# Keys and maxima ahead of the masked queries in the first half of step 1 of a vision tower

**Trace summary.** The page is one execution under the profiler, slowest core; times in us unless marked ns, Lnnn a source line. Parts: engine busy times, 40 slices in busy tenths (PEclk is TensorE's granted clock), DMA queues, the critical chain, the costliest instruction groups (busy, mean ns, idle before and its releaser), DMA issues.

```text
span 200.9 us, 8950 instructions; the slowest of 8 cores (193.8 to 200.9 us)
## 1 busy us (share of the span) xinstructions
PE 174.8 (87%) x3938; PEld 141.7 (71%) x3938; DVE 137.7 (69%) x305; ACT 115.1 (57%) x245; POOL 112.9 (56%) x137
## 2 busy tenths in 40 slices
PE   6689987789789698899967959998999999998991
PEld 5679865568688577587755748876887688886670
DVE  0003776456434649797997748995998978999872
ACT  2012753845667468987673717966786775871220
POOL 8200355720221126675782747999996988882922
PEclk9999996999969979999996999999999999999998
DMA  6999600000000050212100723203132001000002
GB/s 120 248 327 329 224 0 3 5 5 0 3 0 3 0 160 3 55 55 57 43 16 9 236 104 109 77 34 108 55 108 55 3 3 55 8 3 3 3 3 59
DMA packets 6053, 13.54 MB, mean 67 GB/s; under 512 B 1144, under 2 KB 1664, under 8 KB 5888
## 3 DMA queue, kind: packets, MB, share of 16 engines
q1 hardware_dynamic: 5584, 12.09, 19.8%
q10 hardware_dynamic: 432, 0.88, 1.8%
HBM read 12.67 MB, written 0.30 MB: 65 GB/s over the span
## 4 chain that ended last, share of the span: by engine, by line
PE 60%; DVE 11%; POOL 9%; issue 6%; ACT 6%; DMA 5%; ACTq 1%; POOLq 0%; DVEq 0%
PE proj L314 24%; PE scb L456 7%; PE valb L486 5%; DMA xpix<-in_pixels 5%; POOL maxdiag L1236 4%; PE scb L446 4%; PE valb L474 4%; PE proj L386 4%; PE mxb L435 4%; ACT VP L755 2%; POOL h L1213 2%; DVE rowmax L943 2%; PE proj L589 2%; DVE rsum L956 2%; PE valb L589 1%
## 5 line engine op out<-in xcount | busy, mean ns | idle before, releaser
L1236 POOL TENSOR_TENSOR maxdiag<-rowmax,ct 128x288 bf16<-128x288 f32 x72 | 47.8, 684 | 58.9 <-DVE rowmax L943 58.5
L943 DVE TENSOR_REDUCE rowmax<-mxb 128x8 f32<-128x288 f32 x72 | 29.6, 452 | 19.4 <-PE mxb L435 19.1
L956 DVE RECIPROCAL rsum<-valb 128x144 f32<-128x144 f32 x35 | 36.8, 1051 | 4.1 <-PE valb L474 3.8
L764 ACT ACTIVATE probs<-scb 128x576 f32<-128x576 f32 x36 | 23.5, 654 | 26.9 <-PE scb L456 26.8
L314 PE MATMUL proj<-x_hi,w_hi 128*128 128x288 f32 x84 | 27.6, 328 | 4.7 <-DVE gatesT L1127 2.7
L934 DVE TENSOR_SCALAR KM<-kf,ct 128x288 bf16<-128x288 f32 x36 | 23.8, 701 | 6.1 <-ACT kf L702 5.3
L1227 POOL TENSOR_TENSOR w_lo<-wx,w_hi 128x512 fp32r<-128x512 f32 x21 | 26.5, 1278 | 0.2 <-ACT w_hi L735 0.2
L456 PE MATMUL scb<-QM,kf 32*36 32x72 f32 x1152 | 25.4, 228 | 0.0
L314 PE MATMUL proj<-x_lo,w_hi 128*128 128x288 f32 x84 | 24.9, 297 | 0.0
L314 PE MATMUL proj<-x_hi,w_lo 128*128 128x288 f32 x84 | 24.8, 295 | 0.0
L314 PEld LDWEIGHTS proj<-x_hi,w_hi 128*128 128x128 f32 x84 | 15.7, 187 | 10.7 <-issue 4.6
(11 more groups left out here) (162 smaller groups left out, 316.9 us busy)
## 6 DMA issues: line engine op xcount, KB each, us to landing
wx<-in_wqkv SPq DMA_DIRECT2D x15, 256.0 KB, 2.7
wx<-in_wqkv SPq DMA_DIRECT2D x3, 768.0 KB, 15.8
wo<-in_wout SPq DMA_DIRECT2D x8, 256.0 KB, 3.5
gate_all<-gate_dram SPq DMA_DIRECT2D x1, 1152.0 KB, 8.7
w<-in_w_attn SPq DMA_DIRECT2D x2, 512.0 KB, 11.9
xpix<-in_pixels ACTq DMA_DIRECT2D x1, 432.0 KB, 9.7
tokw<-in_tok_W SPq DMA_DIRECT2D x1, 384.0 KB, 8.3
ct<-in_table SPq DMA_DIRECT2D x1, 375.0 KB, 10.2
```

Source lines behind the costliest of these rows:

```text
L764: act_f(probs[:, k % 2].rearrange("p c h t -> p c (h t)"), scb[:, :, 0:NH * T], ACT.Exp, scale=HD ** -0.5)\
L943: v.tensor_reduce(rowmax[:, k % 2, c], mxb[:, c, 0:NH * T].rearrange("p (h t) -> p h t", t=T), AX, ALU.max)\
L956: v.reciprocal(rsum[:, k % 2], (bank[2] if at_end else valb[k % 2])[:, HT:2 * HT]).then_inc(S["rsum_ready"], 1)
L1236: g_.tensor_tensor(maxdiag[:, k % 2, c], rowmax[:, k % 2, c].unsqueeze(2).to_broadcast([P, NH, T]), const("negdiag").unsqueeze(1).to_broad ...
```

**Timings so far.**

| | before |
|---|---|
| median of 3 runs | 203.82 us (203.3 to 204.98) |
| profiled execution, its own time | 202.81 us |
| its span, slowest core (5) | 200.9 us |
| spans of the 8 cores | 193.8 to 200.9 us |
| TensorE busy | 174.8 us (87%) |
| VectorE busy | 137.7 us (69%) |
| ScalarE busy | 115.1 us (57%) |
| GpSimd busy | 112.9 us (56%) |
| chain of waits: TensorE, VectorE, GpSimd, ScalarE | 60%, 11%, 9%, 6% |
| mean granted clock, core 5 | 0.962 |

**Task.**

```python
h = patches(x) @ W.T + b
h = h + attention(layernorm(h))               # step 0
x = layernorm(h)
for e in range(8):                            # steps 1 to 8
    q, k, v = x @ qw.T + qb, x @ kw.T + kb, x @ vw.T + vb      # 16 heads of 16
    p = softmax(q @ k.T * scale)
    acc = acc + ((p @ v) @ ow.T + ob) * gate[e]
return h + acc
```

**Modification.** On ScalarE, the copies of step 1's first half were all queries (bf16 and masked, chunk by chunk) and then keys. They become bf16 queries (with a semaphore of their own, `q_cast`), keys, masked queries. On TensorE, `maxima(1, 0)` moves ahead of the second half's `mean` and of the value projection, and waits for `q_cast` in place of `q_prep`. `scores(1, 0)` now waits for `q_prep`. Two filler matmuls (`keep_warm`, whose product nothing reads) go. On VectorE, `reduce_max(1, 0)` moves ahead of the second half's `center`.

```diff
@@ maxima
-                    wait(("q_prep", s * UNITS + part), ("k_prep", s * UNITS + part))
+                    wait(("q_cast", 1) if (s, p) == (1, 0) else ("q_prep", s * UNITS + part), ("k_prep", s * UNITS + part))
@@ scores
+                if (s, p) == (1, 0):
+                    wait(("q_prep", UNITS + 1))
@@ tensor
             project_qk(1, 0, 0, ("normed", UNITS + 1))
             project_qk(1, 0, 1)
             project_first_out(1)
+            maxima(1, 0)
+            mean(1, 1)
             project_v(1, 0, ("q_prep", UNITS + 1))
-            mean(1, 1)
-            keep_warm(bank[5], 2)
-            maxima(1, 0)
             turn_v(1, 0, ("k_kept", 1))
             variance(1, 1)
@@ keep_q
-                if (s, k) == (1, 0):
-                    act.wait_ge(S["bias_masked"], 1)
@@ scalar
-            keep_q(1, 0)
+            act.wait_ge(S["q_done"], 1)
+            act.wait_ge(S["bias_masked"], 1)
+            for g in range(KC):
+                last = act_f(QB[:, 1, g, half_images(0), 0:T], by_image(proj[0][:, g * HALF:(g + 1) * HALF]), ACT.Identity,
+                             bias=bias[:, 0, 0, g:g + 1], scale=1.0)
+            last.then_inc(S["q_cast"], 1)
             keep_k(1, 0)
+            for g in range(KC):
+                for x in range(2):
+                    last = act_f(QM[:, 1, g, x, half(0)], proj[0][:, g * HALF:(g + 1) * HALF], ACT.Identity,
+                                 bias=qbm[:, 0, x, g:g + 1], scale=xmask[:, x:x + 1])
+            last.then_inc(S["q_prep"], 1)
             keep_vt(1, 0)
             square(1, 1)
             copy_v(1, 0, (0,))
@@ vector
             add_first(1)
+            reduce_max(1, 0)
             center(1, 1)
-            reduce_max(1, 0)
             deviation(1, 1)
```

More of the change, by code:

```diff
@@ L183, in build @@
             "w_hi_ready w_lo_ready x_hi_ready x_lo_ready wo_hi_ready wo_lo_ready o_hi_ready o_lo_ready "
-            "bias_masked q_done q_prep k_done k_kept k_prep vt_done vt_ready v_done v_free_0 v_free_1 "
+            "bias_masked q_done q_cast q_prep k_done k_kept k_prep vt_done vt_ready v_done v_free_0 v_free_1 "
             "max_mm max_ready maxdiag_ready score_done exp_done pv_done rsum_ready o_ready "
```

**Effect.** Run time went down by 0.81%.

Over 20 executions of each kernel the median went from 204.17 to 202.75 us. The ratio is 0.9919, with a 95% interval of 0.9896 to 0.9943, so the change takes off 1.65 us (1.2 to 2.1). The profiled execution of the changed kernel took 203.25 us, and its slowest core, 7, had a span of 201.3 us; single executions scatter by more than the gain, so the two pages are compared stretch by stretch and not by their spans.

The account below looks back on a forecast made before the run. The prediction took a chain across engines, not one busy engine, as the bound. The deviation's broadcast starting at 54.5 instead of 55.27 us saves 0.8 us: 203.8 - 0.8 = 203.0 us, range 201.3 to 204.9.

Parts of the forecast that it names:

- the forecast was 0.8 us: Broadcast of the deviation on TensorE could start at 54.5 instead of 55.27 us, so the kernel gains 0.8 us.
- the keys come 1.0 us earlier: ScalarE's key copies, placed ahead of the masked queries, wait only for their projection and end near 47.8 us, 1.0 earlier.
- the maxima: Step 1's first-half maxima on TensorE, moved ahead of the second half's mean, would be taken near 49.2 us.
- the spread: The spread maxima on GpSimd, reduced ahead of the centring, would end near 51.4 us, 2.8 us earlier.
- most of this is slack: Most of the spread's 2.8 us gain would not shorten the chain; the deviation stays at 53.64 to 53.90 us.
- the value projection slips to about 3.4 us behind the first copy without moving the deviation: On TensorE it moves from 48.97 to about 50.2 us, while the deviation stays at 53.64 to 53.90.
- it waits for the masked queries: Reason given for the later value projection: it needs ScalarE's masked queries, ready near 49.9 us.
- The copy of the values was taken to end at 5.2 us: The value projection's copy would end near 52.0 us, just as the second half is ready to be squared.
- All that follows should shift by this 0.8 us: Everything behind the broadcast of the deviation moves earlier by 0.8 us, giving 203.0 us.
- The way to a slower kernel: TensorE's idling brings clock losses in one or two more places: 206.0 us; chance of over 1% slower 0.14.
- The 1.5 us: Loss assumed per further clock fall, from 16 projections taking 3.73 us at 0.50 against 2.23 at 1.00.
- the core with a fall of the clock at 56 us might be spared: Slowest core escapes its clock loss at 56 us: nearer 201.5 us; chance of over 1% faster 0.24.

**Why the prediction was right in direction and short by half.**

The kernel gained 1.65 us (ratio 0.9919, 0.9896 to 0.9943), and the forecast was 0.8 us. That 203.0 us lies so near the 202.75 measured is partly owed to the base, which was 203.8 us in three runs and 204.17 in twenty.

The main cause is a shorter path at the edit: the score block of step 1's first pair is off the chain that leads to the second half's projections. The second exponential of step 1 came 15.78 us behind the first query copy before and 15.15 after, on all cores whose clock held, 0.63 us. The second cause is that two filler matmuls are gone, and with them the stops in which TensorE waits for its own instructions fall on work that delays less. Putting two fillers back where they delay nothing cost an average core 0.5 us, with the gate load cut so that a larger stop near 116 us did not cover it; and over ten profiles of 8 cores two pairs of images, in steps 2 and 6, took 0.5 us longer together in the kernels with the fillers (3.70 and 3.54 us against 3.56 and 3.16). In the kernels with the cut load, where an average core gained 1.8 us, about 0.6 us is left without a shown cause; fewer falls of the clock may be part of it (mean granted clock 0.965 before, 0.970 after).

- That the keys come 1.0 us earlier was right: from 1.97 to 0.98 us behind the first query copy. So were the maxima (forecast 2.4 us behind it, measured 2.41) and the spread (4.6, measured 4.75, from 7.42), and that most of this is slack: the spread maxima lay ready for 1.7 us.
- That the value projection slips to about 3.4 us behind the first copy without moving the deviation was nearly right: it came at 3.51, and the deviation went from 6.82 to 6.97. The reason given, that it waits for the masked queries, was not what held it: they were done 3.08 us behind the first copy as forecast, and the projection stood behind the second half's mean, which waited for VectorE. Here the sum was mis-sized by a little. The copy of the values was taken to end at 5.2 us and ended at 5.35. The squares were still in time (5.24, before 5.22), but TensorE turned the values at 5.49 instead of 5.32, and ScalarE copied the turned values, which it does ahead of the deviation, at 6.15 instead of 6.00. So the 0.8 us became 8.45 - 7.81 = 0.64 at the broadcast of the deviation.
- "All that follows should shift by this 0.8 us" is the step that failed. It counted the path at the edit and took the code behind it as fixed. The length of TensorE's program had a price as well, up to 100 us later. The stops without a semaphore stood at the same counts of matmuls in every kernel, for instance behind 2,982 of them in step 6, and the two fillers moved the work under them by four matmuls: with fillers the pair of step 6 took 3.39 to 3.71 us in the mean of a profile, without 3.10 to 3.21, and the stop lay inside a run of equal matmuls.
- The way to a slower kernel, that without fillers the clock falls once more and costs 1.5 us, was not seen in the changed kernel: no core's clock fell between 45 and 65 us. But it was real. With the fillers removed and the old order kept, the clock fell near 53 us on five of eight cores and each lost 2.3 us by the second exponential; with the old order of copies and the new order on TensorE it fell on three of eight. The changed kernel has the fillers out as well, so its order keeps the clock up; which part of the order does it, no run shows. The 1.5 us were the 3.73 us of 16 projections at a clock of 0.50 less the 2.23 us of 16 at 1.00. Only 1.05 of it reached the second exponential on the one core where the clock fell there in the kernel before (16.83 against 15.78 us).
- That the core with a fall of the clock at 56 us might be spared was seen in the profile, but such a fall was on one core in sixteen of the two profiles of the kernel before and does not carry the gain.

The order of the copies is what makes the early maxima pay. With the maxima, the reduction and the missing fillers as in the change, but the copies in the old order, the kernel was slower than before, ratio 1.0073 (1.0031 to 1.0116): TensorE stood 1.56 us ahead of the maxima, against 0.49 with the new order, and the second exponential came 16.15 us behind the first query copy even where the clock held.

**What to carry to other kernels.**

When one block of work is moved off a chain, name the chain that binds next and time its last step by rows: here it gave 0.63 us of the 2.7 by which the moved work came earlier. An engine that takes its work in order needs both ends of a move, the earlier work and the earlier operands for it; one end alone, with the fillers out, lost 0.7%. And work that fills an idle engine isn't free because it is off the path: look behind it for stops put down to issue inside a run of equal matmuls, count at which matmul of the program they stand, and weigh them against the clock that the filler holds up.

**What the runs showed of the hardware.**

- A load of 1152 KB to all partitions held up TensorE's instructions: the packets of queue 8 on either side of it started 10.9 to 14.8 us apart, and TensorE stopped for 0.9 to 3.83 us on 33 of 48 cores. With the load cut to 144 KB they came 8.1 to 10.9 us apart, 31 of 32 cores did not stop there, and the kernel before was 3.3 us faster (204.06 to 200.75 us). The Trainium skill, DMA: Bandwidth & Descriptors, section Queues, rings and completion order, has each DMA engine take turns between queues packet by packet; how that turn comes out for such a fetch, no run here shows.
- In ten profiles of kernels whose programs differ by at most four matmuls and their loads, 122 of TensorE's 128 stops over 0.15 us, from 60 us on and with no semaphore, stood at the same five counts of matmuls, and each of the 122 ended 2.2 to 3.3 us after a packet of queue 8 started. Half a microsecond of an average core's time hung on 8 instructions more or less in a stream of about 7,900, far from where they stand. Why only some of these places stop, and why by other amounts on each core, was not found.
- The granted clock had only its two levels, 1.00 and 0.50 (2.4 and 1.2 GHz). Between 45 and 65 us it fell on 1 of 24 cores in the profiles of the kernel before, on 11 of 24 where the two fillers of 0.44 us were out and the change was not complete, and on none of 32 with the whole change, with or without fillers in the gap.
